# Loading sorted blocks from a table of places in SBUF, and spreading the dense weights in shares between them

## The diff under test

The table now holds two numbers for each block, made by VectorE: the element at which its rows begin and the element at which its pair's weights begin. It is written to DRAM as before, and then read back whole to one partition of SBUF. SyncE reads the places of a group with one call for rows and one for weights, without a bounds check; the pads' places are read four at a time. The table is written ahead of the pads instead of behind them. The dense weights are spread in shares of two experts (two DMAs each) instead of a quad at once: two shares before the first block loads, three behind the first three groups, and then one every second turn.

```diff
@@ -48,7 +48,7 @@
     ROW = sorted_rows.shape[1]
     W_LO, W_HI, RSTD, ID = D, D + 1, D + 2, D + 3
     RAW = 2 * E + 2
-    NB = block_table.shape[1]
+    NB = block_table.shape[1] // 2
 
     TURNS = DENSE * E
     GROUP = -(-NB // TURNS)
@@ -164,7 +164,11 @@
         ended = sb("ended", [HALF_NB, 2, PAIRS])
         moved = sb("moved", [HALF_NB, 2, PAIRS])
         block_sum = sb("block_sum", [HALF_NB, 2])
-        block_row = sb("block_row", [HALF_NB, 2], i32)
+        block_number_of = sb("block_number_of", [HALF_NB, 2])
+        pair_of = sb("pair_of", [HALF_NB, 2])
+
+        block_at = sb("block_at", [HALF_NB, 2, 2], i32)
+        block_places = sb("block_places", [1, 2 * NB], i32)
 
         tok_bank = banks[0]
         xc_bank = banks[1]
@@ -285,7 +289,8 @@
 
         z1_done = sem("z1_done")
         gelu_ready = sem("gelu_ready")
-        wb_loaded = [sem("wb_loaded0"), sem("wb_loaded1")]
+        SHARES = E // 2
+        wb_loaded = [sem(f"wb_loaded{c}") for c in range(2 * SHARES)]
         y_done = sem("y_done")
         weighted_ready = sem("weighted_ready")
         sum_ready = sem("sum_ready")
@@ -355,10 +360,25 @@
 
 
                 sp.wait_ge(table_vec, TABLE_VEC)
-                for c in range(PAIRS):
-                    at = sp.value_load(pad_at[0:1, c:c + 1], min_val=0, max_val=PAIRS * CAP)
-                    sp.dma_start(sorted_rows[bass.ds(at, P), :], pads[P * c:P * c + P, :]).then_inc(pads_saved, 16)
-                sp.dma_start(block_table.rearrange("o (p s) -> (o p) s", s=2), block_row[:, :]).then_inc(table_saved, 16)
+                sp.dma_start(block_table.rearrange("o (p s) -> (o p) s", s=4), block_at[:, :, :].rearrange("p s k -> p (s k)"))\
+                    .then_inc(table_saved, 16)
+                sorted_flat = sorted_rows.rearrange("n r -> (n r)")
+                weights_flat = pair_weights.rearrange("c p h -> (c p h)")
+
+                def places(row, max_val):
+                    _, values = nc.values_load_multi_w_load_instructions(
+                        row, engines=[mybir.EngineType.SP], min_val=0, max_val=max_val, skip_runtime_bounds_check_because=
+                        "counted on the chip from at most CAP rows in each pair's region")
+                    return values
+
+                def rows_at(at):
+                    return sorted_flat[bass.ds(at, P * ROW)].rearrange("(p r) -> p r", r=ROW)
+
+                for c0 in range(0, PAIRS, 4):
+                    for c, at in enumerate(places(pad_at[0:1, c0:c0 + 4], PAIRS * CAP * ROW), c0):
+                        sp.dma_start(rows_at(at), pads[P * c:P * c + P, :]).then_inc(pads_saved, 16)
+                sp.wait_ge(table_saved, 16)
+                sp.dma_start(block_places[:, :], block_table).then_inc(table_loaded, 16)
 
                 def save_weights(batch):
                     sp.wait_ge(w_turned_ready, batch + 1)
@@ -372,42 +392,52 @@
                             sp.dma_start(rows.rearrange("r q k n -> r (q k) n"),
                                          w_turned[r:r + ROUTES, :, 0:last_n - first_n]).then_inc(w_saved, 16)
 
-                def spread_weights(u):
+                def spread_weights(c):
+
+                    u, e = c // SHARES, 2 * (c % SHARES)
                     sp.wait_ge(w_saved, 16 * SAVES * (u // BATCH + 1))
+                    wait(sp, weighted_ready, 2 * (c - 2 * SHARES) + 2)
                     for half in range(2):
-                        rows = w_rows[E * half:E * half + E, u, :, :].rearrange("e k n -> e (k n)")
-                        sp.dma_start(wb[u % 2][D * half:D * half + D, :, :],
-                                     rows.unsqueeze(0).to_broadcast([D, E, T])).then_inc(wb_loaded[u % 2], 16)
-
-                def load_block(b):
-                    s = b % SLOTS
-                    wait(sp, block_stored[s], 16 * (b // SLOTS))
-                    at = sp.value_load(block_table[0:1, b:b + 1], min_val=0, max_val=PAIRS * CAP_BLOCKS + PAIRS - 1)
-                    sp.dma_start(block_rows[s][:, :], sorted_rows[bass.ds(at * P, P), :]).then_inc(block_loaded[s], 16)
-                    weights = pair_weights[bass.ds(at // CAP_BLOCKS, 1), :, :].rearrange("c p h -> (c p) h")
-                    sp.dma_start(block_pair[s][:, :], weights).then_inc(block_loaded[s], 16)
+                        rows = w_rows[E * half + e:E * half + e + 2, u, :, :].rearrange("e k n -> e (k n)")
+                        sp.dma_start(wb[u % 2][D * half:D * half + D, e:e + 2, :],
+                                     rows.unsqueeze(0).to_broadcast([D, 2, T])).then_inc(wb_loaded[c % (2 * SHARES)], 16)
+
+                def load_group(k):
+                    for b in group(k):
+                        wait(sp, block_stored[b % SLOTS], 16 * (b // SLOTS))
+                    if len(group(k)) == 0:
+                        return
+                    first, count = first_block(k), len(group(k))
+                    pieces = block_places[0:1, 2 * first:2 * (first + count)].rearrange("o (b k) -> o b k", k=2)
+                    rows = places(pieces[:, :, 0], (PAIRS * CAP_BLOCKS + PAIRS - 1) * P * ROW)
+                    weights = places(pieces[:, :, 1], PAIRS * P * PAIR_COLS)
+                    for b, row, weight in zip(group(k), rows, weights):
+                        s = b % SLOTS
+                        sp.dma_start(block_rows[s][:, :], rows_at(row)).then_inc(block_loaded[s], 16)
+                        sp.dma_start(block_pair[s][:, :],
+                                     weights_flat[bass.ds(weight, P * PAIR_COLS)].rearrange("(p h) -> p h", h=PAIR_COLS))\
+                            .then_inc(block_loaded[s], 16)
 
                 sp.wait_ge(tok_done, NQ)
                 save_weights(0)
-                spread_weights(0)
-                spread_weights(1)
+                for c in range(2):
+                    spread_weights(c)
                 save_weights(1)
-                sp.wait_ge(table_saved, 16)
+                sp.wait_ge(table_loaded, 16)
                 sp.wait_ge(pairs_saved, 16 * 5 * E)
                 sp.wait_ge(pads_saved, 16 * (PAIRS + 1))
                 sp.wait_ge(rows_scattered, 16 * SPARSE * PIECES)
                 AHEAD = 3
                 for k in range(AHEAD):
-                    for b in group(k):
-                        load_block(b)
+                    load_group(k)
+                for c in range(2, SHARES + 1):
+                    spread_weights(c)
                 for r in range(TURNS):
                     u, e = divmod(r, E)
-                    for b in group(r + AHEAD):
-                        load_block(b)
-                    if e == 3 and u > 0:
-                        if u + 1 < DENSE:
-                            sp.wait_ge(weighted_ready, E * u)
-                            spread_weights(u + 1)
+                    load_group(r + AHEAD)
+                    if e % 2 == 0 and r // 2 + SHARES + 1 < SHARES * DENSE:
+                        spread_weights(r // 2 + SHARES + 1)
+                    if e == 6 and u > 0:
                         sp.wait_ge(sum_ready, E * u)
                         sp.dma_start(out_dense[u - 1, :, :], result[(u - 1) % 2][:, :]).then_inc(out_stored[(u - 1) % 2], 16)
                 sp.wait_ge(sum_ready, E * DENSE)
@@ -1066,12 +1096,20 @@
                         elif r == 9:
                             step = nc.vector.tensor_reduce(block_sum[:, :], moved[:, :, :], axis=AX.X, op=ALU.add)
                         elif r == 10:
-                            step = nc.vector.tensor_tensor(block_row[:, :], block_sum[:, :], block_number[0:HALF_NB, :], ALU.add)
+                            step = nc.vector.tensor_tensor(block_number_of[:, :], block_sum[:, :], block_number[0:HALF_NB, :],
+                                                           ALU.add)
                         elif r == 11:
-                            step = nc.vector.tensor_copy(pad_at[:, :], pair_next[0:1, :])
+                            step = nc.vector.tensor_reduce(pair_of[:, :], ended[:, :, :], axis=AX.X, op=ALU.add)
+                        elif r == 12:
+                            step = nc.vector.tensor_scalar(block_at[:, :, 0], block_number_of[:, :], float(P * ROW), None,
+                                                           ALU.mult)
+                        elif r == 13:
+                            step = nc.vector.tensor_scalar(block_at[:, :, 1], pair_of[:, :], float(P * PAIR_COLS), None, ALU.mult)
+                        elif r == 14:
+                            step = nc.vector.tensor_scalar(pad_at[:, :], pair_next[0:1, :], float(ROW), None, ALU.mult)
                         step.then_inc(table_vec, 1)
 
-                TABLE = ((0, 4), (4, 6), (6, 9), (9, 12))
+                TABLE = ((0, 4), (4, 6), (6, 10), (10, 15))
 
                 def choice(batch, first_step, end):
                     own = logits[:, BATCH * batch:BATCH * batch + BATCH, :, :, :].rearrange("p q c a e -> p (q c a) e")
```

(10 more changed lines are left out.)

## What the kernel has to compute

```python
h = _L0_tok_ref(x, W, b)                                  # patches -> 64 features
h = concatenate([cls_tok, h], axis=1)                     # 128 x 197 x 64
h = h + _L0_attn_ref(_layernorm(h), Wq, Wk)
xn = layernorm(layernorm(h)) * gamma + beta
top_vals, top_idx = top_k(xn @ Wr + br, 2)
w_full = softmax(top_vals) on the two chosen experts, 0 on the others
for e in range(8):
    y += (gelu(xn @ W1[e] + b1[e]) @ W2[e] + b2[e]) * w_full[..., e, None]
return h + y
```

## Baseline

| | |
|---|---|
| median of 3 runs | 968.42 us (967.5 to 969.31) |
| profiled execution: time, span | 968.87 us, 967.0 us |
| busy, share of the span | PE 75%, DVE 65%, ACT 56%, POOL 44% |
| chain that ended last, share of the span | PE 40%, SyncE's queue 36%, issue 10% |
| of it SyncE by line | L385 13%, L388 9%, L386 8%, L360 2% |

### Its profile

One profiled execution on the slowest core, in us unless ns is written; L12 is line 12 of the kernel. 1 busy time (PEld: TensorE's weight loads), 2 busy tenths in 40 slices (PEclk: granted clock), 3 DMA queues, 4 the chain that ended last, 5 costly groups with the idle time before them and its releaser, 6 DMA issues.

```text
span 967.0 us, 19001 instructions
## 1 busy us (share of the span) xinstructions
PE 728.8 (75%) x5538; PEld 442.7 (46%) x5538; DVE 628.2 (65%) x1980; ACT 537.8 (56%) x1654; POOL 424.0 (44%) x474
## 2 busy tenths in 40 slices
PE   5878998989899898989877107766868676666772
PEld 2445554655555554545545004434545344344441
DVE  1535667777777777778786305775857666575773
ACT  1446656565666657566665105664747565655562
POOL 0200000175665756667657600453535444453545
PEclk8889999999999999999996558997979797989896
DMA  9898544445354554535301283346465555646430
GB/s 362 164 228 221 211 143 164 171 146 212 117 215 138 192 177 152 199 132 211 120 11 39 42 166 91 103 105 160 113 155 123 144 134 135 145 126 157 109 96 28
DMA packets 97769, 141.50 MB, mean 146 GB/s; under 512 B 51571, under 2 KB 87539, under 8 KB 93683
## 3 DMA queue, kind: packets, MB, share of 16 engines
q1 hardware_dynamic: 85891, 129.29, 46.5%
q0 software_dynamic: 11776, 11.00, 3.9%
HBM read 123.60 MB, written 18.55 MB: 147 GB/s over the span
## 4 chain that ended last, share of the span: by engine, by line
PE 40%; SPq 36%; issue 10%; ACT 6%; DVE 4%; DMA 3%; POOL 1%; POOLq 0%; ACTq 0%; DVEq 0%
PE psum L455 13%; SPq L385 13%; SPq L388 9%; SPq L386 8%; PE psum L480 6%; PE psum L493 5%; PE psum L593 3%; ACT probs L749 2%; DMA xt<-x_in 2%; PE psum L468 2%; ACT stat L789 2%; SPq L360 2%; PE psum L527 2%; PE psum L529 2%; PE psum L504 2%
## 5 line engine op out<-in xcount | busy, mean ns | idle before, releaser
L1400 POOL DMA_INDIRECT out_sorted<-sorted_result,block_rows x176 | 172.6, 981 | 235.1 <-DVE sorted_result L1280 211.7
L1375 POOL DMA_INDIRECT sorted_rows<-rows_all,row_at x192 | 199.1, 1037 | 62.0 <-issue 60.4
L455 PE MATMUL psum<-xt,tok_w_sb 128*64 128x392 f32 x768 | 157.7, 522 | 13.6 <-DMA xt<-x_in 13.6
L656 PE MATMUL psum<-mats_sb,normed 128*128 128x128 f32 x176 | 36.1, 315 | 146.3 <-DVE normed L1297 146.2
L1387 POOL TENSOR_TENSOR h_store<-hidden_hi,hidden_lo 128x394 f32<-128x394 f32 x32 | 32.8, 1025 | 225.8 <-DVE hidden_lo L1239 172.1
L851 ACT ACTIVATE pair_gelu<-psum,block_pair 128x128 f32<-128x128 f32 x352 | 97.7, 374 | 48.8 <-PE psum L668 48.4
L740 ACT ACTIVATE probs<-psum,nmax 99x197 f32<-99x197 f32 x256 | 109.0, 433 | 26.3 <-DVE nmax L1141 25.6
L1287 DVE BATCH_NORM_STATS2 stats<-block_rows 128x6 f32<-128x64 f32 x176 | 38.7, 220 | 110.7 <-DMA block_pair<-pair_weights 110.7
L656 PEld LDWEIGHTS psum<-mats_sb,normed 128*128 128x128 f32 x176 | 20.2, 154 | 188.0 <-issue 188.0
L843 ACT COPY normed_T<-psum 128x256 f32<-128x256 f32 (+1 forms) x64 | 30.0, 469 | 129.8 <-PE psum L656 129.5
L480 PE MATMUL psum<-mats_sb,probs 99*99 99x99 f32 x512 | 69.6, 271 | 41.3 <-ACT probs L749 41.2
(11 more groups left out here) (181 smaller groups left out, 1630.8 us busy)
## 6 DMA issues: line engine op xcount, KB each, us to landing
xt<-x_in SPq DMA_DIRECT2D x31, 2352.0 KB
block_pair<-pair_weights SPq DMA_DIRECT2D x176, 129.5 KB, 2.1
wb<-w_rows SPq DMA_DIRECT2D x16, 788.0 KB, 10.0
block_rows<-sorted_rows SPq DMA_DIRECT2D x176, 34.0 KB, 1.7
sorted_rows<-rows_all,row_at POOLq DMA_INDIRECT x192
out_sorted<-sorted_result,block_rows POOLq DMA_INDIRECT x176, 2.5
xt<-x_in SPq DMA_DIRECT2D x3, 784.0 KB, 5.9
out_dense<-result SPq DMA_DIRECT2D x8, 197.0 KB, 10.2
```

Of the source, the lines that this page charges most:

```text
L455: last = nc.tensor.matmul(tok_bank[D * half:D * half + D, 0:2 * PATCHES], tok_w_sb[:, c, :], xt[p][:, c, half, :], start=(c == 0), stop=(c ...
L1375: nc.gpsimd.indirect_dma_start(sorted_rows, bass.IndirectOffsetOnAxis(row_at[:, u // BATCH, r:r + 1], 0), rows_all[:, u, m, :], None).then ...
L1400: nc.gpsimd.indirect_dma_start(out_sorted, bass.IndirectOffsetOnAxis(block_rows[s][:, ID:ID + 1].bitcast(u32), 0), sorted_result[s][:, :], ...
```

## Forecast, written ahead of the run

SyncE's sequencer was taken to bound the loop before, and the other engines after. From 968 us, 60 us saved over 64 turns and 15 us at the start gave 893 us, range 862 to 928.

## Measured

Faster: a run takes 5.6% less time than it did.

The kernel after takes 915.25 us (median of 4 runs, 910.42 to 916.77) against 968.31 us before; the ratio is 0.9443, with a 95% interval of 0.9406 to 0.948. The profiled execution has a span of 915.0 us, and 967.0 before.

A forecast was written before the change was run, and what follows sets the result against it.

The forecast's parts named there:

- That SyncE bounds the loop before: Loop of turns: no compute engine is full; SyncE's sequencer takes 1.87 us a block, about 5.6 us a turn.
- That the other engines would bind after, at 4.6 to 4.7 us a turn: Loop after: SyncE needs 4.3 us; VectorE's 3.8 plus some 0.8 of TensorE hand-overs bind, saving about 60 us.
- loads of 2.75 blocks: SyncE's turn: 0.4 us of reading and arithmetic per block instead of 0.91, so 2.75 x 1.36 = 3.7 us.
- The start: Ahead of the loop: first statistics near 561 instead of 579 us, of which some 15 us last.
- the pads' end, 10 us earlier: Ahead of the loop: pads read by fours end about 10 us earlier; VectorE had waited 13 us behind them.
- The rival of 972 us: Loop: grouped reads save little, shares quadruple spread DMAs; SyncE stays at 5.8 us, start's gain spent; chance of slower 0.04.

## Looking back

### Why the forecast of 893 us fell 22 us short of the measured 915 us

**The cause of the gain.** The kernel went from 968.3 to 915.3 us because SyncE, whose sequencer sets the length of a turn, is done with a block sooner: reading its places, calculating addresses and issuing its two DMAs takes 1.49 us instead of 1.87. With everything but the shares, and whole quads spread as before, the kernel took 904.8 us; the shares gave back some 10 us of it.

What makes the 0.38 us is read from the timelines. The largest part, 0.27 us, is the bounds check, two instructions behind every read before and none after. Reads cost as much for a block as they did (0.45 us for one number in DRAM, 0.44 to 0.47 for two in SBUF), and the rest, 0.11 us, is mainly address arithmetic. Over 176 blocks the check makes an estimated 48 us (176 x 0.27), which may be most of the gain; no run skips it alone, nor keeps it with the new table, so this share is argued and not shown.

What the table's place does was measured: with the same grouped reads made from the table in DRAM, and everything else as in the kernel after, it took 991.5 us. Two numbers for each block, in this layout, pay only from SBUF. The place also takes away the slow reads behind a spread: before, six of them took 2.14 to 2.84 us, about 12 us more in all than usual ones, while reads from SBUF with whole quads took at most 1.0 us. Grouping is worth 21 us: with one SBUF read for each value it took 936.3 us.

**That SyncE bounds the loop before: right.** The shares alone, which add issues to its sequence and move the same bytes, brought the turn from 5.62 to 6.04 us and the kernel to 985.6 us. The Trainium skill, in Perfetto Trace Analysis, section DMA Optimizations, says that splitting a DMA may let some of the work start sooner. The traces agree on the start: with the shares alone the first block was ready 12 us earlier. In the loop the splitting cost more than it gave: whole quads make VectorE wait six times for blocks, 33.5 us in all, but with them the kernel is 10 us faster.

**That the other engines would bind after, at 4.6 to 4.7 us a turn: the step that failed.** The forecast gave SyncE 4.3 us a turn, saw VectorE's 3.8 us of work with hand-overs as the next limit, and hence saved 60 us in the loop. The measured turn is 5.03 us and the loop saved 37.5. SyncE still sets it. Leaving out one of its two reads, with all other engines' work kept, brought the turn to 4.44 us and the kernel to 875.4 us. Some turns after the last share has been issued, at 847.5 us, the chain of waits leaves SyncE (its last piece there is at 860.6 us). VectorE's sums, one for each turn, then come every 4 us in that chain:

```profile
875.37 0.57 DVE result L1306
...
879.31 0.57 DVE result L1306
...
883.47 0.56 DVE result L1306
```

So the limit of the other engines was put too high (4.6 for about 4.1, by these few turns, in which no weights are spread), and SyncE's need too low. The terms of SyncE's turn: loads of 2.75 blocks take 4.10 us for a forecast of 3.7, because reading and arithmetic, estimated at 0.4 us a block, take 0.53 (1.49 less 0.96); the reads alone, at 0.44 to 0.47 us, use up the estimate, and the address additions left in place (0.17 us for each DMA) come on top. Shares take 0.67 us for 0.6. And 0.26 us weren't in the sum, for stores of results and for reads and issues of 1 to 2 us. Together that is 5.03 for 4.3.

The Trainium skill, in DMA: Bandwidth & Descriptors, section Latency and other measured facts, gives a `tensor_load` a floor of about 600 ns and says that the compiler unrolls four times to amortize it. By these runs one value from SBUF takes 270 ns and from DRAM 445, so there is no such floor here. What several values in one read save depends on more than their number: three, lying every second in the table, take 660 ns from SBUF, and four side by side 300. That the spacing is the reason is likely and not shown; no run changes it alone.

**The start: right in size, not in its path.** The forecast had the first statistics 18 us earlier, of which 15 would last, and 14.7 were measured. It took the pads' end, 10 us earlier, as the larger part. That end came 12 us earlier (551.6 to 539.5 us), but then SyncE waited 8.8 us for VectorE's transpose of the first batch of weights, and it reached the first save only 3.4 us sooner. With the pads read one by one again, each with its bounds check, the kernel took 918.95 us, 3.7 us more, where the pads took 13 us longer; the two intervals overlap. The larger part is what lies behind: 17.8 us from the first save to the first block's read before, 11.7 after, and 5 us less from that read to the first statistics, with a quarter of the weights queued ahead of it.

**The rival of 972 us,** that a group's read costs nearly as much as separate reads and the shares eat the rest, was right in its first premise: three values took 0.66 us in one read and 0.81 in three. Even with a read for each value a turn took 5.40 us and not its 5.8: it missed that single reads from SBUF are short and that the check behind each is gone. Its time doesn't follow from its terms either: 0.2 us more a turn is 13 us, and with the start's 15 us that gives some 966 us.

### What to carry to other kernels

Where one sequencer issues all loads, add up its pieces for a turn, reads of values, checks, address arithmetic and issues, and compare the sum with the busiest engine's. List the instructions behind a read too: the bounds check cost 0.27 us each time here, more than moving one value from DRAM to SBUF saves (0.45 to 0.27 us). Try such parts one at a time; a variant that only drops the check from the kernel before is the run that is missing here. A transfer cut into shares spares the loads behind it a wait, but each share is one more issue; count both before cutting. A piece of setup that ends earlier is worth only what the next wait on its path leaves of it.

### What the runs showed that was not expected

Four places of pads that lie side by side came from SBUF in one read of 0.30 us, where three block places, lying every second, took 0.66. If the spacing is the reason, a table with all rows' numbers side by side, and then all weights', would shorten the two reads of a turn from 1.22 to an estimated 0.6 us (two times 0.30), which is what leaving one of them out saved: 40 us. That wasn't run.

A read of several values from DRAM isn't one access: the grouped reads of two or three values took 1.21 us (median) against 0.45 for one, and the version with groups read from DRAM was slower (991.5 us) than the kernel before (968.8 in the same comparison), which read one value for each block there.

TensorE's granted clock rose as it was kept busier: from 600 to 820 us its mean was 0.93 in the kernel after, at 79% busy, and 0.98 with one read left out, at 84%, and 0.88 in the kernel before, at 71%. It isn't the busy share alone: with whole quads it was 0.91, at 79%. The matmuls of a block's first layer took 326 ns before and 315 after. No run isolates what that gives back.
